# A four-layer graph network: three small edits to VectorE's and GpSimd's work

**Trace summary.** One profiled execution on the slowest core, in us unless ns is written; L12 is line 12 of the kernel. 1 busy time (PEld: TensorE's weight loads), 2 busy tenths in 40 slices (PEclk: granted clock), 3 DMA queues, 4 the chain that ended last, 5 costly groups with the idle time before them and its releaser, 6 DMA issues. The chain is left out here.

```text
span 3811.1 us, 57338 instructions
## 1 busy us (share of the span) xinstructions
PE 2343.2 (61%) x11420; PEld 1401.3 (37%) x11420; DVE 2289.2 (60%) x5259; ACT 1431.6 (38%) x4779; POOL 2208.2 (58%) x2409
## 2 busy tenths in 40 slices
PE   4454666666766367773736777347777756367772
PEld 2233434444346333331624433123333346233331
DVE  4843555555767766656547655684444557766555
ACT  2232222222032199985334333220000032199883
POOL 2476554445008577773367777127777718577773
PEclk8676787778987599876659777566667777599876
DMA  2054665555625133332633333113333325133333
GB/s 49 14 163 160 184 182 173 178 172 170 184 88 168 50 96 103 101 103 77 201 98 103 102 103 102 51 53 104 101 104 104 103 84 159 44 102 102 101 104 103
DMA packets 285048, 432.96 MB, mean 114 GB/s; under 512 B 56485, under 2 KB 221284, under 8 KB 284772
## 3 DMA queue, kind: packets, MB, share of 16 engines
q0 software_dynamic: 95232, 261.03, 22.2%
q1 hardware_dynamic: 161768, 146.25, 13.6%
q10 hardware_dynamic: 27772, 22.75, 1.9%
HBM read 345.00 MB, written 84.83 MB: 113 GB/s over the span
## 5 line engine op out<-in xcount | busy, mean ns | idle before, releaser
L1308 POOL DMA_INDIRECT ring<-table,gidx_d x1568 | 1533.9, 978 | 856.6 <-POOLq L1150 371.3
L1749 PE MATMUL ps<-ring,hot 128*128 x3328 | 1297.4, 511 | 548.1 <-ACT ring L1697 217.3
L1735 DVE TENSOR_TENSOR acc<-acc,ps 128x265 f32 (+2 forms) x1664 | 710.4, 427 | 704.4 <-PE ps L1749 622.9
L1749 PEld LDWEIGHTS ps<-ring,hot 128*128 128x128 f32 x3328 | 671.4, 234 | 1173.7 <-issue 1117.4
L1697 ACT ACTIVATE ring<-ring,edge_aux 128x64 f32<-128x64 f32 (+1 forms) x3528 | 965.0, 355 | 297.0 <-DMA ring<-table,gidx_d 289.4
L872 POOL DMA_INDIRECT sent<-rows,rank_i x416 | 419.7, 1009 | 353.6 <-ACT rows L864 275.9
L1125 PE MATMUL ps_a<-back,hot_a 128*128 128x256 f32 x1024 | 388.9, 475 | 255.1 <-DVE hot_a L1040 250.4
L864 ACT ACTIVATE rows<-ps_e,w_x 128x256 f32<-128x256 f32 x416 | 194.5, 474 | 588.8 <-PE ps_e L1118 575.1
L1051 DVE TENSOR_TENSOR x_sb<-x_sb,ps_a 128x256 f32 x512 | 215.9, 422 | 174.9 <-PE ps_a L1125 162.5
L1125 PEld LDWEIGHTS ps_a<-back,hot_a 128*128 128x128 f32 x1024 | 186.6, 226 | 361.7 <-DVE hot_a L1040 351.1
L1714 DVE TENSOR_TENSOR hot<-iota,local_d 128x512 f32<-128x512 f32 x416 | 286.1, 688 | 15.3 <-issue 15.3
(11 more groups left out here) (301 smaller groups left out, 1733.2 us busy)
## 6 DMA issues: line engine op xcount, KB each, us to landing
back<-sent SPq DMA_DIRECT2D x512, 130.0 KB, 2.5
ring<-table,gidx_d POOLq DMA_INDIRECT x1568, 2.8
hot_s<-one_hots SPq DMA_DIRECT2D x147, 128.0 KB, 2.5
hot_d<-one_hots ACTq DMA_DIRECT2D x147, 128.0 KB, 2.7
low<-low_rows SPq DMA_DIRECT2D x98, 128.0 KB, 4.2
one_hots<-hot SPq DMA_DIRECT2D x98, 128.0 KB, 3.8
sent<-rows,rank_i POOLq DMA_INDIRECT x416, 3.6
table<-h_sb SPq DMA_DIRECT2D x10, 640.0 KB, 3.3
```

Source lines behind the costliest of these rows:

```text
L1308: pool.indirect_dma_start(out=ring[:, c % SLOTS, 0:F], out_offset=None, in_=table, in_offset=bass.IndirectOffsetOnAxis(ap=gidx_d[:, c:c + ...
L1735: dve.tensor_tensor(acc[:, bass.ds(t, 1), 0:W], acc[:, bass.ds(t, 1), 0:W], ps[n % B][:, 0:W].unsqueeze(1), ALU.add).then_inc(added, 1)
L1749: nc.tensor.matmul(ps[n % B][:, 0:W], hot[:, b % 2, n % STEP_C, :], ring[:, bass.ds(slots[n % B], 1), 0:W].rearrange("p o w -> p (o w)"), ...
```

**Old kernel.**

| what | value |
|---|---|
| time, median of 3 | 3802.39 us (3802.2 to 3811.82) |
| the profiled execution: its time, its span | 3812.3 us, 3811.1 us |
| busy: PE, PE's weight loads, DVE, ACT, POOL | 61%, 37%, 60%, 38%, 58% of the span |
| first layer, units with sums and the last sums alone | about 350 to 965 us, 965 to 1070 us |
| look-ups (4, 1, 4 heads) | about 1138 to 1277, 1868 to 1925, 3128 to 3275 us |
| aggregations (4, 1, none, 4 heads) | about 1335 to 1755, 1975 to 2390, 2550 to 3060, 3330 to 3745 us |

**Computes.**

```python
h = jnp.maximum(_layernorm(x), 0.0)
x = x + relu(segment_sum(edge_vals[:, None] * ((h * norm0) @ W0)[dst], src) + b0)    # layer 0
# layer 1: two attention passes, of 4 heads and of 1 head:
e = leaky_relu(al_s[src] + al_d[dst]);  ex = exp(e - segment_max(e, dst)[dst])
out = segment_sum(h[src] * (ex / (denom[dst] + 1e-16))[:, :, None], dst)
# layer 2: the 32 largest features of each row are kept, then a mean over incoming edges
# layer 3: one attention pass of 4 heads
```

**Patch.** Three edits. In the first layer the add of step j - 2, not j - 1, follows the one-hot of step j, also from one unit to the next, and the last two adds come behind all units. In the look-up with 4 heads POOL no longer adds the upper 12 tiles onto the lower 12 of 13; DVE reduces all 25, one piece behind its mask (three before). In the aggregation the one-hots of a step of four chunks are made by four `tensor_scalar` compares with one scalar per partition, not by one `tensor_tensor` over 512 elements.

```diff
+                        late = 2
                         for n, j in enumerate(plan[q]):
                             sort_hot(j)
-                            if n:
-                                add(j - 1)
-                        if plan[q]:
-                            add(plan[q][-1])
+                            if j >= late:
+                                add(j - late)
+                    for j in range(J - late, J):
+                        add(j)
...
-            folds = nh > 1
-            left = NT - NT // 2 if folds else NT
-            lag = 3 if folds else 1
+            lag = 1
...
                     def add_up(k, at):
-                        if folds:
-                            dve.wait_ge(folded, k + 1)
-                        else:
-                            dve.wait_ge(masked, RING + k + 1)
-                        dve.tensor_reduce(at_src[:, bass.ds(k * G, G), 0:nh], picked[:, at, :, :, 0:left], X, ALU.add).then_inc(src_summed, 1)
+                        dve.wait_ge(masked, RING + k + 1)
+                        dve.tensor_reduce(at_src[:, bass.ds(k * G, G), 0:nh], picked[:, at, :, :, :], X, ALU.add).then_inc(src_summed, 1)
...
-                    n_folds = PN * per_piece if folds else 0
                     for c in range(SLOTS):
                         gather(pool, ring, table, c)
-                        for k in range(c * n_folds // SLOTS, (c + 1) * n_folds // SLOTS):
-                            of = picked[:, k % RING, :, :, :]
-                            pool.wait_ge(masked, RING + k + 1)
-                            pool.tensor_tensor(of[:, :, :, 0:NT - left], of[:, :, :, 0:NT - left], of[:, :, :, left:NT], ALU.add).then_inc(folded, 1)
...
                 def hots(b):
-                    return begin + b + 1 + min(b + 1, with_aux)
+                    return begin + STEP_C * (b + 1) + min(b + 1, with_aux)
...
-                        dve.tensor_tensor(hot[:, b % 2, :, :], iota[:, :].unsqueeze(1).broadcast_to([P, STEP_C, P]),
-                                          local_d[:, STEP_C * b:STEP_C * (b + 1)].unsqueeze(2).broadcast_to([P, STEP_C, P]),
-                                          ALU.is_equal).then_inc(hot_made, 1)
+                        for i in range(STEP_C):
+                            n = STEP_C * b + i
+                            dve.tensor_scalar(hot[:, b % 2, i, :], iota[:, :], local_d[:, n:n + 1], None, ALU.is_equal).then_inc(hot_made, 1)
```

More of the change, by code:

```diff
@@ L1360, in look_up @@
                 masked = sem(st, "masked")
-                folded = sem(st, "folded")
                 src_summed = sem(st, "src_summed")
```

**Forecast.** It took DVE to limit the first layer's last sums and the changed look-up, and POOL the aggregation. From 3802 us it subtracted 31 (first layer) and 20 (look-up), added 3 (aggregation): 3754, taken as 3757 us, range 3725 to 3793.

**After the run.** The edit saved 2.8% of the run time.

The changed kernel took 3700.3 us (median of 4, 3698.2 to 3705.44) beside 3807.11 us for the kernel before on the same chip: a ratio of 0.9719, 95% interval 0.9694 to 0.9743, about 107 us less. The forecast was 3757 us, from 3725 to 3793.

A forecast was written before the change was run, and what follows sets the result against it.

The forecast's parts named there:

- The aggregation: Four compares replace one in 416 steps; POOL sets the pace, DVE stays off the path; about 3 us slower in four layers.
- strongest way to slower: In the aggregation, new compares hold up POOL's 1,352 gathers by 5%: 68 us, about 3822 us; slower given 0.06.
- The look-up: Two layers of 98 pieces: without POOL's folds DVE needs 1.31 us a piece, not 1.41; 20 us less.
- The first layer's last 128 sums: Sums running alone: add finds its product ready, pair falls from 0.79 us to DVE's busy 0.65; about 16 us less.
- The units before them: First layer's other 384 sums, alternating with TensorE's expansions: a tenth of the adds' remaining 145 us wait, 15 us less.

**Why the prediction was wrong.**

It forecast faster, 3757 us in a range from 3725 to 3793, and the kernel took 3700.3. Faster was right; three of the four terms of its sum were off, one of them in kind.

**The aggregation, forecast 3 us slower, became 41 us faster: this is the step that failed in kind.** The prediction held that POOL sets the pace there with 40 gathers in 50 us, that DVE is off the path, and so that the form of DVE's one-hots brings nothing and costs only the first step of each layer. The first two are true. The conclusion is not, since DVE's long compare held up the gathers on the engine that does set the pace. In the trace of before, 940 gathers ran with no long compare beside them and took 950 ns on average. All 145 that started 0.05 to 0.5 us after a long compare took over 1.0 us, 1.24 us on average; of the 311 that started up to 0.95 us before one, 1 did. The delay of each of the 145 is, within 0.03 us, what is left of the compare 0.13 us after the gather began. A pair from the timeline of that trace (start, duration, instruction), where the compare starts 0.08 us before the gather:

```profile
1390.17 0.68 DVE L1714 TENSOR_TENSOR hot<-iota,local_d 128x512 f32<-128x512 f32 x1
1390.25 1.43 POOL L1308 DMA_INDIRECT ring<-table,gidx_d  x1 [0.30 <-issue]
```

The gather takes 1.43 us in place of 0.95. The excess over the median adds up to 46 us in the 1568 gathers before and 6 us after. The short compares touch a gather too, but let go of it sooner; in the timeline of the changed kernel:

```profile
1324.60 0.87 DVE L1706 TENSOR_SCALAR hot<-iota,local_d 128x128 f32<-128x128 f32 x4
1324.70 1.00 POOL L1309 DMA_INDIRECT ring<-table,gidx_d  x1 [0.30 <-SPq L1675]
```

Four of them take 0.87 us in all, more than the 0.69 of the long one, yet the gather that starts 0.10 us behind the first loses 0.05 us. No gather in the aggregations of the changed kernel took over 1.06 us. With the one-hots changed alone the kernel took 3779.41 us beside 3814.05, and the gathers' mean fell from 978 to 950 ns. With the old long compare put beside the new ones as a spare that nobody reads, the kernel took 3764.48 us, and with a spare reduce of one input and the same 0.67 us in its place 3717.81. Of those 47 us, 34 lie in the aggregations, the only stage in which the two kernels differ, and the gathers' excess over the median differs by 53 us (56 and 3).

The spare compare and the spare reduce differ in what they write too, 512 elements a partition and 4. The look-up in the changed kernel's trace decides between the two: there DVE's mask multiplies 400 elements from PSUM by 400 from SBUF and writes 400 to SBUF in 0.83 us, and the gathers beside it lose nothing. Gathers that started 0.05 to 0.5 us after an instruction of DVE:

| instruction of DVE, kernel | gathers | mean, us | longest, us |
|---|---|---|---|
| long compare, two inputs from SBUF, before | 145 | 1.24 | 1.46 |
| the same as a spare in the changed kernel | 174 | 1.20 | 1.46 |
| four short compares, changed kernel | 151 | 0.97 | 1.06 |
| spare reduce, one input from SBUF | 139 | 0.95 | 0.95 |
| mask, one input from SBUF and one from PSUM, changed kernel | 46 | 0.95 | 0.95 |

So it is neither the length nor the writing of 400 elements, and of the long instructions in the table only the one with two inputs from SBUF holds a gather up. The prediction even named the coupling, but backwards: its strongest way to slower was that the new compares would hold up the gathers by 5%. It did not ask whether the old one already did. The trace of before held the clue: a mean of 978 ns over a median of 949.

The Trainium skill, page "SBUF — State Buffer", section "Who interferes with whom", says that a VectorE instruction with two inputs in SBUF contends with a GpSimd instruction that reads SBUF, and that a `tensor_reduce` never does on this chip; the runs with the spare compare and the spare reduce agree (981 and 951 ns a gather). The same section says that the loser waits for the whole instruction of the other; the traces agree in that the gather's delay ends with the compare. What the gather reads at that moment (its indices are in SBUF) no run here shows.

**The look-up, forecast 20 us faster, gave 50: a term mis-sized.** The mechanism was right. POOL's folds (its adds of the upper tiles onto the lower ones) held the reduces, and without them DVE sets the pace. The prediction priced DVE's piece (one mask and one reduce, 98 in each look-up) at 1.06 us of busy time before, plus 0.19 us for the longer reduce, plus 0.06 of waits, 1.31 us. It measured 1.14. The 0.19 was right (where nothing waited, masks before followed each other at 0.95 us at the median, and 0.95 + 0.19 = 1.14); the 1.06 was not. Busy time per piece was taken from an engine that kept stopping: an instruction behind a wait counts at its full length, while one in a row of others begins before the last has ended. The timeline of before, DVE, where nothing waited:

```profile
1204.71 0.83 DVE L1434 TENSOR_TENSOR picked<-ps_s,hot_hi 128x400 f32<-128x400 f32 x1
1205.39 0.35 DVE L1426 TENSOR_REDUCE at_src<-picked 128x208 f32 x1
1205.65 0.85 DVE L1434 TENSOR_TENSOR picked<-ps_s,hot_hi 128x400 f32<-128x400 f32 x1
```

0.83 + 0.35 us of instructions pass in 0.94 us from start to start. And after:

```profile
1159.35 0.83 DVE L1429 TENSOR_TENSOR picked<-ps_s,hot_hi 128x400 f32<-128x400 f32 x1
1160.04 0.54 DVE L1421 TENSOR_REDUCE at_src<-picked 128x400 f32 x1
1160.49 0.83 DVE L1429 TENSOR_TENSOR picked<-ps_s,hot_hi 128x400 f32<-128x400 f32 x1
```

Start to start 1.14 us. What had set the look-up's 139 us before is POOL's own list, read in the timeline of before, POOL alone:

```profile
1197.29 0.96 POOL L1308 DMA_INDIRECT ring<-table,gidx_d  x1 [0.16 <-issue]
1198.27 0.55 POOL L1457 TENSOR_TENSOR picked<-picked 128x192 f32<-128x192 f32 x1
1198.97 0.96 POOL L1308 DMA_INDIRECT ring<-table,gidx_d  x1 [0.16 <-issue]
1199.95 1.03 POOL L1457 TENSOR_TENSOR picked<-picked 128x192 f32<-128x192 f32 x2
1201.14 0.96 POOL L1308 DMA_INDIRECT ring<-table,gidx_d  x1 [0.16 <-issue]
```

A gather and a fold take 1.68 us and a second fold 0.49, so 72 x 1.68 + 26 x 0.49 = 134 us of the 139: POOL had next to no slack. With the same folds ahead of the gathers the masks and reduces ended after 97 us, and the kernel took 3911.37 us since the gathers then came by themselves. With the look-up's edit alone it took 3765.81 us beside 3814.05.

**The first layer's last 128 sums, forecast 16 us faster, gave 18.** The prediction let a pair of one-hot and add fall from 0.79 us to DVE's busy 0.65 once the add no longer waits for its product. In the windows of 50 us it went from 0.79 to 0.68 us (126 and 148 instructions), and where nothing waits it takes 0.64 (starts 0.34 and 0.30 us apart). This step held. The sum has a slip in it: 0.79 - 0.65 is 0.14, not 0.13, and times 128 that is the 18 us measured; that the two agree so closely is luck, since the pair fell by 0.12 and 138 pairs ran behind the last scatter.

**The units before them (rounds of 8 scatters, over which the other 384 sums are spread), forecast 15 us faster, gave 2 in the full change and none with that edit alone** (3792.48 us beside 3814.55, with 17.9 us saved behind the last scatter and units of 16.4 us, 16.2 before). From the first one-hot to the last scatter's end the four profiled kernels with the old order took 606 to 618 us and the four with the new one 604 to 611, so a gain of a few us could hide there, but not 15. The prediction took a tenth of the adds' wait as time; that wait was not on the path. In the trace of before, a unit's end:

```profile
616.10 0.47 ACT L864 ACTIVATE rows<-ps_e,w_x 128x256 f32<-128x256 f32 x1 [0.53 <-PE ps_e L1118]
...
616.53 0.97 POOL L872 DMA_INDIRECT sent<-rows,rank_i  x1 [0.30 <-issue]
...
617.81 0.97 POOL L872 DMA_INDIRECT sent<-rows,rank_i  x1 [0.30 <-issue]
...
623.05 0.17 DVE L907 COPY rows<-src_x 128x8 f32<-128x8 f32 x1 [2.85 <-DMA sent<-rows,rank_i]
```

POOL issues its scatters 1.28 us apart with only "issue" between them. The unit's last chunk of rows is scaled at 616.57 and still waits until 617.81 for POOL; then the scatter has to land before DVE's next copy of sources into the row buffer can begin. In the changed kernel the same rows were ready earlier:

```profile
614.24 0.47 ACT L864 ACTIVATE rows<-ps_e,w_x 128x256 f32<-128x256 f32 x1 [0.29 <-PE ps_e L1119]
...
615.53 1.29 POOL L872 DMA_INDIRECT sent<-rows,rank_i  x1 [0.30 <-issue]
...
617.12 0.97 POOL L872 DMA_INDIRECT sent<-rows,rank_i  x1 [0.30 <-issue]
...
621.73 0.17 DVE L907 COPY rows<-src_x 128x8 f32<-128x8 f32 x1 [5.03 <-DMA sent<-rows,rank_i]
```

The last chunk is scaled at 614.71 and waits 2.4 us for POOL in place of 1.2 (2.39 and 1.66 on average over 33 units). From one copy to the next a unit still takes 16.2 to 16.3 us, and DVE waits longer for the scatters; its copies before and after:

```profile
L907 DVE COPY rows<-src_x 128x8 f32<-128x8 f32 x52 | 9.2, 179 | 198.1 <-DMA sent<-rows,rank_i 198.1
```

```profile
L907 DVE COPY rows<-src_x 128x8 f32<-128x8 f32 x52 | 9.1, 177 | 269.8 <-DMA sent<-rows,rank_i 269.8
```

One thing more is in these lines: a scatter takes 1.29 us after, where the others take 0.97. From 614.36 to 616.43 us DVE makes three long one-hots for the expansions there (two of 128x1024 in uint8 and one in bf16, by `tensor_scalar` with one tensor and a scalar per partition as inputs); before, they began at 617.79, as the last scatter went out. The scatters of a unit's end lie 1.28 us apart on average before and 1.42 after. So an instruction with one tensor as input may hold POOL up as well; no run tried that alone. That deeper row buffers would free the units was not tried.

**The main cause of the measured 107 us** is POOL, in two places: 48 us because it no longer has folds between its gathers in the look-up, and 35 us because its gathers in the aggregation are no longer held up by DVE's long compare of two inputs from SBUF (each edit alone); the first layer's edit alone gave 22 us, 18 of them in the last sums.

**What to carry to other kernels.**

An engine that is off the path can still slow the one that is on it: before pricing an edit at nothing, compare the mean and the median of the pacing engine's instructions, and look at what runs beside the long ones. To price an engine that is about to set the pace, take the distance from start to start where nothing waits, not its busy time per piece, which is too high while it keeps stopping. And a wait is worth time only if what follows it is not waiting for something else: follow it to the end of the loop's cycle first.

**What the runs showed of the hardware.**

A gather that POOL issues takes 0.95 us, and up to 1.47 us when it starts while DVE runs a 128x512 float32 compare of two SBUF inputs (up to 1.64 us with that compare as a spare behind the short ones); the delay is what is left of the compare 0.13 us after the gather began. In the kernel before, a gather that starts ahead of the compare loses nothing (1 of 311 took over 1.0 us). An equally long reduce of one input costs it nothing (951 ns on average with 416 of them), nor does a 0.83 us mask with one input in SBUF and one in PSUM. Four 128x128 compares with one scalar each take 0.87 us in a row, 0.2 us from start to start, though the profile shows each at 304 ns on average; the prediction had priced four at up to 1.5 us.
